# Slot tables of two MoE layers: one-hot matrices stored with two tiles interleaved innermost, the tile-number product moved from GpSimd to VectorE, and the accumulator copy issued with the weights

### What is the reference?

```python
def _L0_ffn_ref(x, wg, w_gate, w_down):
    ...
    gates = jax.nn.softmax(tokens @ wg, axis=-1)      # idx1, idx2: the two largest
    loc1 = jnp.cumsum(mask1, axis=0) - mask1          # place of the row within its expert
    loc2 = jnp.cumsum(mask2, axis=0) - mask2 + jnp.sum(mask1, axis=0, keepdims=True)
    ...
    f1 = idx1 * C + jnp.minimum(loc1_s, C - 1)        # slot of the row
    f2 = idx2 * C + jnp.minimum(loc2_s, C - 1)
    disp = disp.at[f1].add(tokens * keep1[:, None])
    disp = disp.at[f2].add(tokens * keep2[:, None])
    h = jax.nn.gelu(jnp.einsum('ecd,edf->ecf', disp, w_gate), approximate=False)
    eo = jnp.einsum('ecf,efd->ecd', h, w_down).reshape(Ee * C, Dd)
    return (g1 * keep1)[:, None] * eo[f1] + (g2 * keep2)[:, None] * eo[f2]

x = x + 0.5 * _L0_ffn_ref(_layernorm(x), wg, w_gate, w_down)
x = x + _L0_attn_ref(_layernorm(x), Wq, bq, Wk, bk, Wv, bv, Wo, bo, gamma)
x = x + 0.5 * _L0_ffn_ref(_layernorm(x), wg, w_gate, w_down)
```

### What was edited?

`eqa`, `oha` and `ohb` hold the 8 tiles of a round as 4 pairs, with the two tiles of a pair next to each other in the innermost dimension; `iota` holds each column number twice. The product with the tile number is issued on VectorE, behind `ohb`; GpSimd's loop is gone. The matmuls read their columns with a step of two elements. In the first layer the copy of `x` into `acc` is issued right behind the loads of the weights, and is still waited for at the end of the routing block.

```diff
-            nc.vector.tensor_copy(c["iota"][:], iota_c[:])
+            nc.vector.tensor_copy(c["iota"][:], iota_c[:].unsqueeze(2).to_broadcast([P, P, 2]))
...
-            eqa = [rb(f"eqa{i}", [P, TPH, P], BF16) for i in range(NOH)]
-            oha = [rb(f"oha{i}", [P, TPH, 2, P], BF16) for i in range(NOH)]
-            ohb = [rb(f"ohb{i}", [P, TPH, P], BF16) for i in range(NOH)]
+            pairs = [P, TPH // 2, P, 2]
+            eqa = [rb(f"eqa{i}", pairs, BF16) for i in range(NOH)]
+            oha = [rb(f"oha{i}", [P, TPH // 2, 2, P, 2], BF16) for i in range(NOH)]
+            ohb = [rb(f"ohb{i}", pairs, BF16) for i in range(NOH)]
...
                     sp.dma_start(raw[:], w.rearrange("(k p) f -> p k f", p=P)).then_inc(next_in, 16)
+                if table is None:
+
+                    sp.dma_start(acc[0:T].rearrange("(a b) d -> a (b d)", a=P),
+                                 x.rearrange("(a b) d -> a (b d)", a=P)).then_inc(acc_set, 16)
+                    sp.dma_start(acc[T:T + CAP].rearrange("(a b) d -> a (b d)", a=P),
+                                 x[0:CAP].rearrange("(a b) d -> a (b d)", a=P)).then_inc(acc_set, 16)
                 sp.wait_ge(meta_ready, 1)
                 sp.wait_ge(gates_ready, 1)
...
                 sp.wait_ge(rows_sent, 16 if table is None else 32)
                 if table is None:
-
-                    sp.dma_start(acc[0:T].rearrange("(a b) d -> a (b d)", a=P),
-                                 x.rearrange("(a b) d -> a (b d)", a=P)).then_inc(acc_set, 16)
-                    sp.dma_start(acc[T:T + CAP].rearrange("(a b) d -> a (b d)", a=P),
-                                 x[0:CAP].rearrange("(a b) d -> a (b d)", a=P)).then_inc(acc_set, 16)
                     sp.wait_ge(acc_set, 32)
...
-                for n in range(NH):
-                    pool.wait_ge(matched, n + 1)
-                    tiles = slice(n % (NH // 2) * TPH, (n % (NH // 2) + 1) * TPH)
-                    nc.gpsimd.tensor_tensor(oha[n % NOH][:, :, 0, :], eqa[n % NOH][:],
-                                            c["tile_id"][:, tiles].unsqueeze(2).to_broadcast([P, TPH, P]),
-                                            ALU.mult).then_inc(hot_tile, 1)
...
-                    nc.scalar.activation(oha[n % NOH][:, :, 1, :], eqa[n % NOH][:], ACT.Copy,
+                    nc.scalar.activation(oha[n % NOH][:, :, 1], eqa[n % NOH][:], ACT.Copy,
                                          scale=c["part_id"][:]).then_inc(hot_part, 1)
...
-                hot_shape = [P, TPH, P]
-                iota = c["iota"][:].unsqueeze(1).to_broadcast(hot_shape)
+                iota = c["iota"][:].unsqueeze(1).to_broadcast(pairs)
                 for n in range(NH):
...
-                    over_cols = lambda a: a[:, tiles].unsqueeze(2).to_broadcast(hot_shape)
+                    over_cols = lambda a: a[:, tiles].rearrange("p (g j) -> p g j", j=2).unsqueeze(2).to_broadcast(pairs)
                     if n >= NOH:
                         dve.wait_ge(placed, n - NOH + 1)
                     nc.vector.tensor_tensor(eqa[s][:], iota, over_cols(cola[i]), ALU.is_equal).then_inc(matched, 1)
                     nc.vector.tensor_tensor(ohb[s][:], iota, over_cols(colb[i]), ALU.is_equal).then_inc(hot, 1)
+                    dve.wait_ge(matched, n + 1)
+                    nc.vector.tensor_tensor(oha[s][:, :, 0], eqa[s][:], over_cols(c["tile_id"]), ALU.mult).then_inc(hot_tile, 1)
...
-                        last = nc.tensor.matmul(ps_tab[:], ohb[n % NOH][:, t, :], oha[n % NOH][:, t],
+                        last = nc.tensor.matmul(ps_tab[:], ohb[n % NOH][:, t // 2, :, t % 2], oha[n % NOH][:, t // 2, :, :, t % 2],
                                                 start=(n == 0 and t == 0), stop=(n == NH - 1 and t == TPH - 1))
...
-            "ones": sb("ones", [P, P], BF16), "iota": sb("iota", [P, P], BF16), ...
+            "ones": sb("ones", [P, P], BF16), "iota": sb("iota", [P, P, 2], BF16), ...
```

More of the change, by code:

```diff
@@ L1351, in macaron @@
             "ident": sb("ident", [P, P]), "causal": sb("causal", [P, P]), "before": sb("before", [P, P], BF16),
-            "ones": sb("ones", [P, P], BF16), "iota": sb("iota", [P, P], BF16), "tile_id": sb("tile_id", [P, NT], BF16), "part_id": sb("part_id", [P, 1]),
+            "ones": sb("ones", [P, P], BF16), "iota": sb("iota", [P, P, 2], BF16), "tile_id": sb("tile_id", [P, NT], BF16), "part_id": sb("part_id", [P, 1]),
             "dummy_row": sb("dummy_row", [P, NCOL]), "rank": sb("rank", [P, E]),
```

### What does the profiler show before the change?

How to read it: one execution, slowest core, us unless ns; L and a number is a source line. 1 busy time by engine, 2 the same in 40 slices (tenths; PEclk the granted TensorE clock), 3 DMA queues, 4 the chain that set the end, 5 groups by cost and what they waited for, 6 DMA issues and landing times. The chain is left out here.

```text
span 2484.0 us, 42550 instructions
## 1 busy us (share of the span) xinstructions
PE 2196.2 (88%) x15553; PEld 1894.5 (76%) x15553; DVE 1552.2 (62%) x3144; ACT 794.7 (32%) x1508; POOL 1256.2 (51%) x1183
## 2 busy tenths in 40 slices
PE   5239999999999993999999999636999999999997
PEld 3118898999998992777777777414989989989996
DVE  5965665666655653776776776694555555555554
ACT  3222333333333331333333333322333333333332
POOL 4665666666666664333333343463444444444444
PEclk9559999999999996999999999756999999999998
DMA  4652333333333332232232232221233233333333
GB/s 136 105 165 39 78 47 79 79 45 80 77 47 79 78 46 53 63 80 55 76 84 52 75 84 55 89 2 60 44 79 81 44 77 80 47 76 79 47 78 42
DMA packets 154661, 172.78 MB, mean 70 GB/s; under 512 B 41056, under 2 KB 134496, under 8 KB 154464
## 3 DMA queue, kind: packets, MB, share of 16 engines
q0 software_dynamic: 61760, 97.21, 21.0%
q1 hardware_dynamic: 92864, 75.10, 11.7%
HBM read 103.73 MB, written 62.20 MB: 67 GB/s over the span
## 5 line engine op out<-in xcount | busy, mean ns | idle before, releaser
L708 DVE CAST f_gh<-f_gelu 128x512 fp32r<-128x512 f32 x514 | 243.0, 473 | 614.0 <-ACT f_gelu L667 609.8
L667 ACT ACTIVATE f_gelu<-f_ps_up 128x512 f32<-128x512 f32 x514 | 308.1, 599 | 974.2 <-PE f_ps_up L71 974.2
L69 PE MATMUL f_ps_out<-f_wdh,f_gh 128*128 128x256 f32 x2048 | 575.0, 281 | 0.3 <-DVE f_gl L64 0.2
L71 PE MATMUL f_ps_out<-f_wdl,f_gh 128*128 128x256 f32 x2048 | 573.2, 280 | 0.0
L70 PE MATMUL f_ps_out<-f_wdh,f_gl 128*128 128x256 f32 x2048 | 571.5, 279 | 0.0
L69 PE MATMUL f_ps_up<-f_xh,f_wgh 128*128 128x512 f32 x1028 | 413.9, 403 | 5.7 <-DVE f_xl L64 5.7
L71 PE MATMUL f_ps_up<-f_xl,f_wgh 128*128 128x512 f32 x1028 | 408.2, 397 | 0.0
L70 PE MATMUL f_ps_up<-f_xh,f_wgl 128*128 128x512 f32 x1028 | 407.1, 396 | 0.0
L69 PEld LDWEIGHTS f_ps_out<-f_wdh,f_gh 128*128 128x128 f32 x2048 | 383.9, 187 | 29.1 <-DVE f_gl L64 6.7
L70 PEld LDWEIGHTS f_ps_out<-f_wdh,f_gl 128*128 128x128 f32 x2048 | 384.2, 188 | 23.5
L71 PEld LDWEIGHTS f_ps_out<-f_wdl,f_gh 128*128 128x128 f32 x2048 | 384.9, 188 | 0.0
(11 more groups left out here) (236 smaller groups left out, 3634.4 us busy)
## 6 DMA issues: line engine op xcount, KB each, us to landing
f_wg_raw<-in_w_gate SPq DMA_DIRECT2D x18, 1024.0 KB, 4.9
f_wd_raw<-in_w_down SPq DMA_DIRECT2D x18, 1024.0 KB, 8.5
a_qd<-a_q SPq DMA_DIRECT2D x512, 32.0 KB, 2.0
a_xb<-after_moe POOLq DMA_DIRECT2D x18, 512.0 KB, 4.6
out_rows<-a_x POOLq DMA_DIRECT2D x17, 512.0 KB, 5.1
dispatch_rows<-a_xn POOLq DMA_DIRECT2D x17, 512.0 KB, 3.9
r_x<-in_x SPq DMA_DIRECT2D x16, 512.0 KB, 9.1
f_xg<-in_x,f_idx_row POOLq DMA_INDIRECT x136, 2.8
```

What stands on the lines that cost most here:

```text
L69: nc.tensor.matmul(out, ah, bh, start=first, stop=False)
L71: return nc.tensor.matmul(out, ah, bl, start=False, stop=final)
L667: nc.scalar.activation(g[s][:], ps_up[s][:], ACT.Gelu).then_inc(g_ready, 1)
L708: nc.vector.tensor_copy(gh[s][:], g[s][:]).then_inc(gh_ready, 1)
```

### How fast was the old version?

| | |
|---|---|
| median of 3 runs | 2487.19 us (2486.37 to 2488.89) |
| profiled execution | 2485.48 us, span 2484.0 us |
| busy over the span: PE, DVE, ACT, POOL | 2196.2, 1552.2, 794.7, 1256.2 us |
| line 584, matmuls of the slot tables | 256, 59.6 us busy; 116.1 us idle before them, ended by the GpSimd product of line 466 |

### What was expected?

The prediction took VectorE and GpSimd in turns as the old bound, 3.97 us a round, and TensorE's matmuls as the new, about 1.9. Saving 2.07 x 32 = 66 us gave 2421 us, range 2411 to 2448.

### What happened to the run time?

Faster: a run takes 2.9% less time than it did.

| | before | after |
|---|---|---|
| median | 2488.04 us (4 runs, 2486.37 to 2489.16) | 2414.73 us (4 runs, 2414.31 to 2416.59) |
| span of the profiled execution | 2484.0 us | 2413.3 us |
| ratio | | 0.9707 (95% interval 0.9695 to 0.9719) |

The kernel became 73 us faster by the medians and 70.7 us by the spans of the two profiled executions; the forecast was 2421 us. Both slot tables shrank, and nothing else of that size moved: the stretch between the two tables took 1465.4 us in both kernels, and those ahead of the first and behind the second agree within 0.5 us.

What follows compares the result with a forecast made beforehand.

Steps and rivals of the forecast that it cites:

- GpSimd and VectorE took turns: In each 3.97 us round of the slot tables, the two engines alternate; 1.7 us of each round are GpSimd's.
- Pairs halve a pass: In the slot-table rounds, adjacent two-byte pairs in every operand halve each VectorE pass from 1.14 to about 0.6 us.
- The way to a slower kernel that the prediction named: Slot-table rounds: runs of two elements double a VectorE pass to 2.28 us, 2578 us in all; slower got chance 0.03.
- TensorE would hold the round at about 1.9 us: In the slot-table rounds, 8 matmuls, 1.86 us at half clock, bound the shortened round, saving 66 us over 32 rounds.
- The columns read at a step of two: In the slot-table matmuls, TensorE might read such columns more slowly, eating part of the gain; no separate size given.
- The copy adds nothing, but keeps the first table's gain: In the first layer, the copy issued at 66 us ends near 105 instead of 150, keeping that layer's 33 us.

### Why was the prediction right, and which term was off?

**Main cause.** The kernel lost 70.7 us of its span because both slot tables run 35.4 us faster: a round of three element-wise passes and 8 matmuls fell from 3.97 to 1.81 us. Before, it was two VectorE passes of 1.14 us and a product on GpSimd of 1.7 us, one after the other; now it is three VectorE passes of 0.60 us. Over the 32 rounds of the two tables that is 32 x 2.16 = 69 us; the rest, 0.9 us a table, lies at its two ends.

**GpSimd and VectorE took turns: right.** The prediction read from the timeline that a VectorE pass of two operands did not run while GpSimd's product ran: `eqa` took 2.91 us beside the product, `ohb` 1.21. Two runs bear it out. With the product moved to VectorE but the old layout kept (2469.06 us), `eqa` took 1.22 us and the round 3 x 1.14 = 3.40. With the product put back on GpSimd in the new layout (2452.72 us), `ohb` took 0.68 us and `eqa` 2.38, ending half a microsecond, about one pass, behind the product. The Trainium skill, "GPSIMD Engine Reference", "Key points", says that GpSimd shares its SBUF interfaces with VectorE and contends with instructions of two SBUF inputs; these rows agree.

**Pairs halve a pass: right.** The prediction expected about 0.6 us for a pass in place of 1.14, since the broadcast operand no longer repeats one element innermost. Measured 0.60 us. With the layout alone undone the kernel took 2469.06 us in place of 2414.73, with 1.14 us a pass; there the broadcast operand is the only one whose elements are not adjacent. The Trainium skill, "VectorE: DVE Perf Modes", "What auto-detection actually checks", gives twice the rate where every tensor is 16-bit with a step of one; the trace agrees, and shows that an innermost run of just two elements is enough. The way to a slower kernel that the prediction named, runs of two elements doubling a pass to 2.28 us, did not occur.

**TensorE would hold the round at about 1.9 us: off, on the safe side.** The prediction took the 8 matmuls at half clock, 1.86 us, as the floor of the round and forecast 66 us of gain. That term was mis-sized. The matmuls of the first rounds ran without a gap, and meanwhile the granted clock rose from 0.50 to 1.00, 3.0 us after the first matmul in the first table and 5.9 us after it in the second; from then on 8 matmuls took 1.07 us. VectorE's three passes, 1.81 us, became the floor. The tables gained 70.9 us, 4.7 more than the forecast's 66.2. An estimate from these rows: at half clock throughout, 16 x 1.86 us from the first matmul would have ended each table 1.6 us later, so the clock gave about 3 us of the 4.7, and the rounding of 1.86 up to 1.9 most of the rest. The Trainium skill, "TensorE: Matmul & The Clock Gate", "Part 1: The HAM clock gate (the "warmup" mystery)", tells that the array's clock is gated by how busy it is; here the clock stayed at 0.50 where TensorE waited 2.10 us a round for GpSimd, where it waited 1.54 with the layout undone, and where it waited 1.04 with the product back on GpSimd in the new layout. The columns read at a step of two, named as a loss that could eat part of the gain, cost nothing that can be seen: with the product back on GpSimd in the new layout, where the clock stayed at 0.50, 8 matmuls at that step took 1.87 us, against 1.86 us without it at the same clock.

**The copy adds nothing, but keeps the first table's gain: right, for about half of it.** With the copy alone put back behind the gates' transfer, the kernel took 2433.29 us: the table was ready at 133.0 us, and all engines waited until 150.0 for the copy. With the copy alone moved in the old kernel, the time stayed (2487.14 beside 2486.01 us, ratio 0.9991 to 1.001). So the early copy is worth 18.6 us here and nothing by itself. The prediction credits it with all of the first layer's 33 us. That is too much: a copy that ends at 150 us, as the prediction has it, holds up a table ready at 133.7 us (166.7 before, less 33) by some 16 us only.

**The parts do not add up, and why.** The product's move with the early copy saved 17 us against the kernel before of the same session (2469.06 beside 2486.01), the layout with the early copy 33 us (2452.72), all three changes 71 (2414.73, taken in another session). The move swaps 1.7 us on GpSimd for a pass on VectorE, which costs 1.14 us in the old layout and 0.60 in the new: 0.56 or 1.1 us a round, 18 or 35 us over 32 rounds, beside the 17 and 38 us that the runs show for it.

**What stays open.** The medians differ by 73 us and the spans by 70.7; the kernel before itself lay between 2484.84 and 2489.86 us over its runs, which covers that rest.

### What carries over to other kernels?

Where a row of VectorE with two operands is much longer than its twin of the same shape, look at what GpSimd does in that time: what a move off GpSimd costs is then VectorE's own pass, not the row that the profile shows. Before a stage is shortened, list every wait at its end: the copy that ended 16 us ahead of the old table would have taken back 18.6 us of the gain.
For 16-bit element-wise work with a broadcast operand, try interleaving two rows innermost, if the consumer can read at a step of two: here it brought a pass from 1.14 to 0.60 us. Then every other engine of the stage has to be sized again, TensorE with its clock.

### What did the runs show of the hardware?

- A matmul's operands of two bytes read at a step of two elements cost no more than adjacent ones: at a granted clock of 0.50, 8 matmuls took 1.87 us at that step (the product back on GpSimd in the new layout) and 1.86 without it (the kernel before).
- VectorE's passes and GpSimd's product, all of two SBUF operands, exclude each other for whole instructions, also where VectorE's pass is the fast, paired one: a pass of 0.68 us by its row became 2.38 us behind GpSimd's product, and the product's row 2.27 us with 0.44 us of it behind the pass before it.
- TensorE's granted clock went from 0.50 to 1.00 while matmuls followed each other without a gap, 3.0 us after the first matmul of one table and 5.9 us after that of the other, and stayed at 1.00 with 1.07 us busy in each 1.81 us afterwards. It stayed at 0.50 where TensorE idled 1.04, 1.54 or 2.10 us after every 8 matmuls of 1.86 us.
